# Attention with group norms on one core: when a unit's result is copied out, and unsplit fp32 in the last stage

## The chip, the core and the metric

The kernel runs on one core of a Trainium2 chip. A core has five engines that run their own instruction streams and meet at semaphores: TensorE (PE, matrix products; its weight loads are listed as PEld), VectorE (DVE), ScalarE (ACT), GpSimd (POOL) and SyncE (SP, which here only issues DMA). The metric is the time of one execution on the device, in microseconds.

## The reference

The input x has shape (4, 56, 56, 256), fp32. Two layers follow each other. Cut to what matters:

```python
# layer 0: full attention over the 3136 pixels of an image, 8 heads of 32
qkv = einsum('bhwc,cd->bhwd', gn(x), w_qkv)            # -> q, k, v: 4 x 8 heads x 3136 x 32
attn = softmax(einsum('bnqd,bnkd->bnqk', q * s, k * s))   # s = 32 ** -0.25
x = x + einsum('bhwc,cd->bhwd', einsum('bnqk,bnkd->bnqd', attn, v), w_proj)
# layer 1: along each image row, gates by a sigmoid
y = gn(x)                                              # group norm, 32 groups
f, g, h = y @ Wf + bf, y @ Wg + bg, y @ Wh + bh        # 256 -> 32, 32, 256
x = x + einsum('bhij,bhjo->bhio', sigmoid(einsum('bhik,bhjk->bhij', f, g)), h)
```

## The kernel before

**Three stages.** The first (`part_a`) normalizes x and makes q, k and v. The second (`part_b`) is attention. The third (`last_stage`, names with c_) projects attention's result, adds x, takes the second group norm and does layer 1. Channels lie on the partitions; the 3136 tokens of an image are seven chunks of CW = 448.

**Precision.** An fp32 matmul is two instructions on TensorE for one of a rounded type (fp32r). Where two rounded parts are used instead (`three_passes`, L271 to L273), a product is high x high, high x low and low x high, and each operand must first be split: ScalarE copies it to fp32r (the high part), then GpSimd or VectorE subtracts (the low part).

**The attention stage.** A unit is one chunk of queries of one group of four heads: 4 images x 2 groups x 7 chunks = 56 units. A unit goes over its keys in tiles of 128. 3136 is 24.5 tiles, so two units in a row share one: an even unit has 24 tiles and a tail tile (`score_tails`, L1342) that also holds the next unit's last keys; the odd unit has 24 tiles. Per tile (a step n) the engines do this:

- TensorE: scores of step n (`score_tile`, L1332), then the weighted values of step n - 2 (`weighted_tile`, L1350), which add up over the unit in one PSUM bank, `b_out`. Entering an odd unit, the values of the tail tile are used twice, once for each unit.
- ScalarE: exp of one head (448 columns), then exp of the other three (1344 columns), both at L1590. Scores of step n + 1 wait for the first exponential of step n, and the values of step n for both.
- VectorE: adds of the probabilities for the softmax's sums (L1407 for a unit's first two, L1411 for the rest). GpSimd starts DMA transfers that add one tile and the tail (L1738, L1744) and merge the sums; eight buffers of probabilities form a ring, and tile 7 of a unit needs the buffer that L1738 read.

When a unit's last values are in `b_out`, ScalarE copies them out (`copy_out`, L1417) and only then may TensorE begin the next unit's values. As the values run two steps behind the scores, this falls to the next unit's second tile (kt == LAG - 1 == 1). In ScalarE's order the copy follows both exponentials of that tile.

**The last stage.** It goes over N = 28 chunks, a chunk per step s. The projection and the statistics of chunk s run BEHIND = 9 steps ahead of the second layer's work on chunk n = s - 9. In a step TensorE does, in this order: `f_g(n)`, `scores(n - 1)` (L907), `weighted_h(n - 2)` (L919), `project(s)` while there are chunks, `h_rows(n)`, and `residual(n - 1)` (L875). Of it, project, f_g and h_rows are three_passes. ScalarE does `evacuate_fg` (L975), the high part of the next chunk (L969), the sigmoid (L981), `results` (L988) and the high part of an attention chunk (L964). The two small averages of a group norm (L229, L248) and the sigmoid's input lie in the same PSUM bank, so TensorE waits for the sigmoid before them, once per image.

**Entry of the last stage.** After the last values TensorE runs `first()`, the projection of chunk 0, then the last unit's row sums (`row_sums`, L1392 and L1395), which wait for VectorE's last add; then it leaves the branch of the attention stage and goes into `rest()`. ScalarE splits chunk 0 ahead of the last `copy_out`, and chunks 1 and 2 behind it; GpSimd's low parts (L1021) follow. The loads of attention chunks use AR = 5 slots, and slot n is refilled when chunk n - 5 is split.

Of the kernel before, what the change touches and what calls it, by code (L numbers as in the profile page):

```python
# [32 lines left out]
F32 = mybir.dt.float32  # L33
# [9 lines left out]
CH = C // P  # L43
# [658 lines left out]
def last_stage(nc, ctx, k, B, d, w_proj, Wf, bf, Wg, bg, Wh, bh, out):  # L702
# [4 lines left out]
    SPLITS = 3  # L707
    FIRST = 3
# [3 lines left out]
    ROW, ROWS, QUADS = 64, 8, 2  # L712
# [37 lines left out]
    bias_fg = late("bias_fg", [2 * CK, 1])  # L750
# [41 lines left out]

    def after_last(n, step):

        b, c = divmod(n - step, NC)
        return b if c == NC - 1 and 0 <= b < B else None

    def sync(sp, att_ready):

        def load_att(n):  # L800
            b, c = divmod(n, NC)
            att_ready(n)
            sp.wait_ge(att_split, START + prior(n, AR))
# [9 lines left out]
        def load_rest():  # L813
# [3 lines left out]
            sp.dma_start(bias_fg[0:CK], bf.rearrange("(p a) -> p a", a=1)).then_inc(w_loaded, 16)  # L817
            sp.dma_start(bias_fg[CK:], bg.rearrange("(p a) -> p a", a=1)).then_inc(w_loaded, 16)
# [37 lines left out]
    def tensor(pe):  # L856
        def project(n):
            pe.wait_ge(att_split, START + n + 1)
            for ch in range(CH):
                pe.wait_ge(y_done, START + max(0, 2 * n + ch - 1))  # L860
                ws = slice(ch * P, (ch + 1) * P)
                for g in range(G):
                    last = three_passes(nc, bank_p[ch][:, 0:CW], (wp_high[:, g, ws], wp_low[:, g, ws]),
                                        (att_high[n % SPLITS][:, g, :], att_low[n % SPLITS][:, g, :]),
                                        g == 0, g == G - 1)
# [33 lines left out]
        def scores(n):  # L899
            pe.wait_ge(fg_read, START + 2 * (n + 1))  # L900
# [59 lines left out]
    def scalar(act):  # L960
        def split_att(n):
            act.wait_ge(att_loaded[n % AR], START + 16 * (n // AR + 1))
            act.wait_ge(p_done, START + 2 * prior(n, SPLITS))
            nc.scalar.copy(att_high[n % SPLITS][:], att[:, n % AR]).then_inc(att_split_high, 1)  # L964

# [890 lines left out]
```

## Time and profile before

| | |
|---|---|
| runs, us | 3050.86, 3054.35, 3054.41; median 3054.35 |
| profiled execution, us | 3052.28; its span on the core 3050.2 |
| busy, share of the span | TensorE 96%, VectorE 90%, ScalarE 87%, GpSimd 21% |
| attention, from the first to the last exponential | 303.8 to 2751.4 us |
| mean granted TensorE clock | 0.99 |

The span is the time from the first to the last instruction. The profile times single instructions from its start. Busy shares are averages; where two instructions of an engine overlap, the later one's start counts from before the end of the earlier one, so that starts tell an engine's pace better than lengths. Idle time is put down to the instruction or transfer that released the engine.

### The profile page before, as it was taken

To read this page: it belongs to the slowest core of one execution; us is meant where nothing else is said; L and a number is where in the kernel's file an instruction comes from. 1 tells how busy PE (TensorE), PEld (TensorE's weight loads), DVE (VectorE), ACT (ScalarE), POOL (GpSimd) and SP (SyncE) were. 2 spreads that over 40 slices of the span, in tenths; PEclk is the share of its full clock that TensorE was granted. 3 is DMA by queue.
4 is the path that set the end of the run, shared out by engine and by line. 5 is a ranking of instruction groups with operands and counts; after the bars stand their busy time and mean duration, and the time that the engine had idled before them with its cause. 6 is when DMAs were issued, how large, how long until landed. Compare 5 with 4: busy or idle time off the path is not lost.

```text
span 3050.2 us, 76017 instructions
## 1 busy us (share of the span) xinstructions
PE 2926.3 (96%) x31980; PEld 1386.8 (45%) x31980; DVE 2732.7 (90%) x2012; ACT 2653.3 (87%) x3335; POOL 629.2 (21%) x799
## 2 busy tenths in 40 slices
PE   7998999999999999999999999999999999997999
PEld 6887333333333333333333333333333333335887
DVE  5664899999999999999989999999899999997654
ACT  5655999999998999999989999999899999993444
POOL 2222012221222122212212221222122212214220
PEclk9999999999999999999999999999999999998999
DMA  8789455575557555755575557555755557554532
GB/s 304 298 313 355 118 97 96 98 166 103 98 93 168 100 97 99 162 101 97 97 166 95 97 100 170 98 97 100 167 92 97 101 101 160 95 86 151 152 92 74
DMA packets 164587, 407.96 MB, mean 134 GB/s; under 512 B 23968, under 2 KB 120992, under 8 KB 163232
## 3 DMA queue, kind: packets, MB, share of 16 engines
q0 software_dynamic: 41840, 194.71, 39.3%
q1 hardware_dynamic: 122416, 208.51, 20.1%
q8 instruction: 247, 4.05, 0.6%
q14 instruction: 84, 0.69, 0.1%
HBM read 124.03 MB, written 109.60 MB: 77 GB/s over the span
## 4 chain that ended last, share of the span: by engine, by line
PE 40%; ACT 26%; issue 21%; DVE 7%; DMA 4%; POOL 1%; ACTq 0%; SPq 0%; DVEq 0%; POOLq 0%
ACT b_prob L1590 24%; PE b_out L1350 15%; PE b_scores L1332 13%; DMA b_other<-b_prob 3%; DVE b_other L1411 3%; DVE b_total L1411 3%; PE c_bank L271 2%; PE c_bank L272 2%; PE c_bank L273 2%; PE a_bank L271 1%; PE b_scores L1342 1%; ACT b_prob_tail L1590 1%; POOL a_xn_low L556 1%; PE a_bank L273 1%; PE a_bank L272 1%
## 5 line engine op out<-in xcount | busy, mean ns | idle before, releaser
L1590 ACT ACTIVATE b_prob<-b_scores 128x448 f32<-128x448 f32 (+1 forms) x2688 | 2290.4, 918 | 83.7 <-PE b_scores L1332 48.7
L1350 PE MATMUL b_out<-b_prob,b_v_st 128*32 128x448 f32 x10752 | 1293.3, 552 | 17.6 <-ACT b_att L1417 17.5
L1332 PE MATMUL b_scores<-b_q_st,b_k_st 32*128 32x448 f32 x16128 | 1191.3, 396 | 32.1 <-ACT b_prob L1590 27.0
L1332 PEld LDWEIGHTS b_scores<-b_q_st,b_k_st 32*128 32x128 f32 x16128 | 668.9, 184 | 1035.8 <-ACT b_prob L1590 949.8
L1411 DVE TENSOR_TENSOR b_total<-b_total,b_prob 128x1792 f32<-128x1792 f32 x560 | 1123.0, 2005 | 0.2
L1411 DVE TENSOR_TENSOR b_other<-b_other,b_prob 128x1792 f32<-128x1792 f32 x505 | 1016.0, 2012 | 19.2 <-ACT b_prob L1590 13.4
L1350 PEld LDWEIGHTS b_out<-b_prob,b_v_st 128*32 128x32 f32 x10752 | 217.0, 108 | 435.8 <-issue 402.5
L1759 POOL DMA_DIRECT2D b_total<-b_total x162 | 132.5, 818 | 566.9 <-DMA b_total<-b_other 363.6
L1407 DVE TENSOR_TENSOR b_other<-b_prob 128x1792 f32<-128x1792 f32 x56 | 113.7, 2031 | 46.6 <-ACT b_prob L1590 46.6
L1777 POOL DMA_DIRECT2D b_inv<-inv_scratch x216 | 108.2, 509 | 215.3 <-DMA inv_scratch<-b_inv_few 205.7
L1751 POOL DMA_DIRECT2D b_total<-b_other x55 | 48.9, 890 | 483.1 <-issue 474.0
L975 ACT ACTIVATE c_fg<-c_bank,c_bias_fg 32x448 f32<-32x448 f32 x56 | 35.0, 626 | 121.3 <-PE c_bank L273 120.6
L1738 POOL DMA_DIRECT2D b_other<-b_prob x55 | 49.3, 897 | 411.9 <-DVE b_other L1411 210.2
L1407 DVE TENSOR_TENSOR b_total<-b_prob 128x1792 f32<-128x1792 f32 x56 | 112.5, 2009 | 15.2 <-ACT b_prob L1590 15.2
L616 DVE SCALAR_TENSOR_TENSOR a_parts<-a_bank,a_parts 128x448 fp32r<-128x448 f32 x112 | 69.8, 623 | 62.8 <-ACT a_parts L512 62.8
L1021 POOL TENSOR_TENSOR c_att_low<-c_att,c_att_high 128x896 fp32r<-128x896 f32 x28 | 65.9, 2360 | 149.9 <-ACT c_att_high L964 149.9
L271 PE MATMUL a_bank<-a_xn_high,a_w_high 128*128 128x448 f32 x224 | 86.5, 386 | 10.1 <-POOL a_xn_low L556 9.8
L1077 DVE TENSOR_TENSOR c_yn_low<-c_yn,c_yn_high 128x896 fp32r<-128x896 f32 x28 | 30.6, 1092 | 64.4 <-ACT c_yn_high L969 64.4
L512 ACT ACTIVATE a_parts<-a_bank 128x448 fp32r<-128x448 f32 x112 | 60.9, 544 | 28.7 <-PE a_bank L273 22.1
L272 PE MATMUL a_bank<-a_xn_low,a_w_high 128*128 128x448 f32 x224 | 82.8, 369 | 0.0
L273 PE MATMUL a_bank<-a_xn_high,a_w_low 128*128 128x448 f32 x224 | 82.7, 369 | 0.0
L556 POOL TENSOR_TENSOR a_xn_low<-a_xn,a_xn_high 128x896 fp32r<-128x896 f32 x28 | 59.5, 2126 | 76.9 <-ACT a_xn_high L493 76.9
(153 smaller groups left out, 2256.0 us busy)
## 6 DMA issues: line engine op xcount, KB each, us to landing
b_other<-b_prob POOLq DMA_DIRECT2D x55, 896.0 KB, 7.0
b_total<-b_other POOLq DMA_DIRECT2D x55, 896.0 KB, 6.9
q_scratch<-a_parts SPq DMA_DIRECT2D x56, 448.0 KB, 7.9
k_scratch<-a_parts SPq DMA_DIRECT2D x56, 448.0 KB, 7.7
b_q_st<-q_scratch SPq DMA_DIRECT2D x56, 448.0 KB, 3.6
b_total<-b_prob_tail POOLq DMA_DIRECT2D x55, 448.0 KB, 9.7
b_total<-b_total POOLq DMA_DIRECT2D x54, 448.0 KB, 4.7
a_x_in<-in_x SPq DMA_DIRECT2D x28, 448.0 KB, 8.7
```

The lines of the kernel that those rows point to most:

```text
L271: nc.tensor.matmul(out, lh, rh, start=first, stop=False)
L272: nc.tensor.matmul(out, lh, rl, start=False, stop=False)
L273: return nc.tensor.matmul(out, ll, rh, start=False, stop=last)
L556: nc.gpsimd.tensor_tensor(xn_low[:, :, s], xn[:, c % XR], xn_high[:, :, s].bitcast(F32), ALU.subtract) \
L616: v.scalar_tensor_tensor(out=parts[:, n, 1, :], in0=bank_q[i % 3][:, 0:CW], scalar=SCALE, in1=parts[:, n, 0, :].bitcast(F32), op0=ALU.mult ...
L1332: last = nc.tensor.matmul(scores[:, bank_of(side, h), 0:CW], k_st[g][ks][rows, cols], q_st[rows, slot, qs, :], start=n == 0, stop=n == len ...
L1350: last = nc.tensor.matmul(out_ps[h * HD:(h + 1) * HD, 0:CW], v_st[g][:, of, h * HD:(h + 1) * HD], probs[:, h, :], start=first, stop=done)
L1407: nc.vector.tensor_tensor(out, prob[:, ring(kt - 1)], prob[:, ring(kt)], ALU.add).then_inc(added, 1)
L1411: nc.vector.tensor_tensor(out, out, prob[:, ring(kt)], ALU.add).then_inc(added, 1)
L1590: nc.scalar.activation(into[:, to, :], scores[:, of, 0:CW], ACT.Exp, bias=-SHIFT).then_inc(exps, 1)
L1759: pool.dma_start(total[0:rows, u % 3], total[rows:2 * rows, u % 3], accum_op=ALU.add).then_inc(folded, 16)
L1777: pool.dma_start(inv[h * HD:(h + 1) * HD, :], d["inv"][u, h:h + 1].broadcast_to([HD, CW])) \
```

## The change

There are three parts.

1. In the attention stage, ScalarE's `copy_out` of the unit before moves ahead of the three-head exponential of the unit's second tile: it now stands between that tile's two exponentials.
2. In the last stage, the first WHOLE = 2 chunks of attention's result are projected from unsplit fp32. Their splits fall away, those of chunks 2, 3 and 4 take their places in the order, and the waits that free buffers are renumbered.
3. f and g of all 28 chunks are made from unsplit fp32: four matmuls of 224 columns for six of 448, the two halves of a chunk on partitions 0 to 63 and 64 to 127 of the bank. ScalarE evacuates them with four instructions instead of two, for which the biases are loaded twice. f_g waits for the normalized chunk alone; the wait for its split goes to h_rows, and VectorE's norm, which overwrites the chunk, gets a wait for f_g.

```diff
+    WHOLE = 2
@@
+    def freed_splits(n):
+        return n - SPLITS + 1 if n - SPLITS >= WHOLE else 0
@@ load_att
-            sp.wait_ge(att_split, START + prior(n, AR))
+            if WHOLE <= n - AR:
+                sp.wait_ge(att_split, START + n - AR - WHOLE + 1)
+            elif n >= AR:
+                sp.wait_ge(p_done, START + 2 * (n - AR + 1))
@@ load_rest
-            sp.dma_start(bias_fg[0:CK], bf.rearrange("(p a) -> p a", a=1)).then_inc(w_loaded, 16)
-            sp.dma_start(bias_fg[CK:], bg.rearrange("(p a) -> p a", a=1)).then_inc(w_loaded, 16)
+            for half in range(2):
+                for j, of in enumerate((bf, bg)):
+                    sp.dma_start(bias_fg[(2 * half + j) * CK:(2 * half + j + 1) * CK],
+                                 of.rearrange("(p a) -> p a", a=1)).then_inc(w_loaded, 16)
@@ project
-            pe.wait_ge(att_split, START + n + 1)
+            if n < WHOLE:
+                pe.wait_ge(att_loaded[n], START + 16)
+            else:
+                pe.wait_ge(att_split, START + n - WHOLE + 1)
...
+                    if n < WHOLE:
+                        last = nc.tensor.matmul(bank_p[ch][:, 0:CW], wp_all[:, g, ws], att[:, n, g, :],
+                                                start=g == 0, stop=g == G - 1)
@@ f_g
-            pe.wait_ge(yn_split, START + n + 1)
-            pe.wait_ge(fg_read, START + 2 * n)
-            for ch in range(CH):
-                last = three_passes(nc, bank_fg[0:2 * CK, 0:CW], (w_high[:, ch, 0:FG], w_low[:, ch, 0:FG]),
-                                    (yn_high[:, n % HR, ch, :, 0:SIDE], yn_low[:, n % HR, ch, :, 0:SIDE]),
-                                    ch == 0, ch == CH - 1)
+            pe.wait_ge(normed, START + CH * (n + 1))
+            pe.wait_ge(fg_read, START + 4 * n)
+            for ch in range(CH):
+                for half in range(2):
+                    last = nc.tensor.matmul(bank_fg[half * 2 * CK:(half + 1) * 2 * CK, 0:HALF], w_all[:, ch, 0:FG],
+                                            yn[:, n % 2, ch, half * ROWS // 2:(half + 1) * ROWS // 2, :],
+                                            start=ch == 0, stop=ch == CH - 1)
@@ h_rows
+            pe.wait_ge(yn_split, START + n + 1)
@@ tensor: first and rest
-            pe.wait_ge(wp_split, START + 2)
+            pe.wait_ge(wp_loaded, START + 16)
             project(0)
         def rest(banks_free):
+            pe.wait_ge(wp_split, START + 2)
@@ evacuate_fg
-            for j in range(2):
-                nc.scalar.activation(fg[:, n % 2, j, 0:CW], bank_fg[j * CK:(j + 1) * CK, 0:CW], ACT.Identity,
-                                     bias=bias_fg[j * CK:(j + 1) * CK, :]).then_inc(fg_read, 1)
+            for half in range(2):
+                for j in range(2):
+                    rows = slice((2 * half + j) * CK, (2 * half + j + 1) * CK)
+                    nc.scalar.activation(fg[:, n % 2, j, half * HALF:(half + 1) * HALF], bank_fg[rows, 0:HALF],
+                                         ACT.Identity, bias=bias_fg[rows, :]).then_inc(fg_read, 1)
@@ scalar: first and second
-            split_att(0)
+            split_att(WHOLE)
...
-            split_att(1)
-            split_att(2)
+            split_att(WHOLE + 1)
+            split_att(WHOLE + 2)
@@ vector: norm
+            dve.wait_ge(fg_done, START + prior(n, 2))
@@ part_b, scalar: fast
-                    exp(into, slice(3 * (n % 2), 3 * (n % 2) + 3), slice(1, HG))
                     if u and kt == LAG - 1:
                         copy_out(act, nc.scalar.copy, u - 1, (u - 1) % 2, (u - 1) // 2, NK + first_step(u))
+                    exp(into, slice(3 * (n % 2), 3 * (n % 2) + 3), slice(1, HG))
```

## Rows read from the trace of the kernel before

**Rows 1.** A pair of units, by engine; busy us and instructions of each
```profile
2625.19:2711.39 86.20, 84.91 (x1004) 32.98 (x1000) 84.13 (x48) 84.19 (x101) 18.06 (x26) 1.00 0.56 95
```

**Rows 2.** Waits of the attention stage, 400 to 2740 us: total, times, longest
```profile
PE b_out L1350 <- ACT b_att L1417: 34.6, 53, 0.8
ACT b_prob L1590 <- DMA b_other<-b_prob: 27.0, 15, 5.4
```

**Rows 3.** Timeline into an odd unit, TensorE then ScalarE: start, length, idle before
```profile
2709.66 0.96 PE L1350 MATMUL b_out<-b_prob_tail,b_v_st 128*32 128x448 f32 x8
2712.07 0.96 PE L1350 MATMUL b_out<-b_prob_tail,b_v_st 128*32 128x448 f32 x8 [0.65 <-ACT b_att L1417]
2712.82 0.96 PE L1350 MATMUL b_out<-b_prob,b_v_st 128*32 128x448 f32 x8
2713.72 0.47 PE L1332 MATMUL b_scores<-b_q_st,b_k_st 32*128 32x448 f32 x4
...
2710.22 1.29 ACT L1590 ACTIVATE b_prob<-b_scores 128x1344 f32<-128x1344 f32 x1
2711.39 0.54 ACT L1417 COPY b_att<-b_out 128x448 f32<-128x448 f32 x1
2711.80 0.58 ACT L1590 ACTIVATE b_prob<-b_scores 128x448 f32<-128x448 f32 x1
```

**Rows 4.** Timeline of TensorE into an even unit
```profile
2665.78 0.96 PE L1350 MATMUL b_out<-b_prob,b_v_st 128*32 128x448 f32 x8
...
2668.19 0.96 PE L1350 MATMUL b_out<-b_prob,b_v_st 128*32 128x448 f32 x8 [0.65 <-ACT b_att L1417]
2669.08 0.47 PE L1332 MATMUL b_scores<-b_q_st,b_k_st 32*128 32x448 f32 x4
```

**Rows 5.** Two stretches of the last stage, by engine, columns as in rows 1
```profile
2860.00:2910.00 50.00, 50.00 (x442) 42.90 (x442) 30.61 (x54) 22.95 (x37) 12.85 (x6) 1.00 0.48 141
2985.00:3040.00 55.00, 55.00 (x570) 45.35 (x570) 25.06 (x40) 27.30 (x47) 0.69 (x1) 1.00 0.23 70
```

**Rows 6.** The last copy of the stage, TensorE and ScalarE
```profile
2751.45 0.96 PE L1350 MATMUL b_out<-b_prob,b_v_st 128*32 128x448 f32 x8 [0.19 <-ACT b_prob L1590]
...
2752.53 0.53 ACT L1417 COPY b_att<-b_out 128x448 f32<-128x448 f32 x1 [0.17 <-PE b_out L1350]
```

**Rows 7.** Timelines of ScalarE and TensorE after a long wait
```profile
927.54 1.73 ACT L1590 ACTIVATE b_prob<-b_scores 128x448 f32<-128x448 f32 x2 [4.59 <-DMA b_other<-b_prob]
...
928.14 0.68 PE L1332 MATMUL b_scores<-b_q_st,b_k_st 32*128 32x448 f32 x8 [4.38 <-ACT b_prob L1590]
```

**Rows 8.** Timeline of VectorE, first adds of two units
```profile
2670.92 2.01 DVE L1407 TENSOR_TENSOR b_total<-b_prob 128x1792 f32<-128x1792 f32 x1
...
2713.50 2.01 DVE L1407 TENSOR_TENSOR b_total<-b_prob 128x1792 f32<-128x1792 f32 x1
```

**Rows 9.** Entry of the last stage: TensorE, VectorE, and a stretch with its PEclk
```profile
2761.19 0.71 PE L271 MATMUL c_bank<-c_att_high,c_wp_high 128*128 128x448 f32 x1 [8.78 <-issue]
...
2765.59 0.96 PE L1392 MATMUL b_scores<-b_total,ones 128*32 128x448 f32 x8
...
2757.14 2.01 DVE L1411 TENSOR_TENSOR b_other<-b_other,b_prob 128x1792 f32<-128x1792 f32 x1
...
2754.90:2765.10 10.20, 3.91 (x11) 3.51 (x12) 4.88 (x4) 0.00 (x0) 10.20 (x3) 0.50 0.16 47
```

**Rows 10.** Around f and g: timelines, and one group by form (count, busy, mean ns)
```profile
2864.51 0.44 PE L271 MATMUL c_bank<-c_yn_high,c_w_high 128*64 128x448 f32 x1
...
2865.89 0.67 PE L907 MATMUL c_bank<-c_fg 32*64 32x56 f32 x16
...
2912.03 1.28 ACT L975 ACTIVATE c_fg<-c_bank,c_bias_fg 32x448 f32<-32x448 f32 x2 [4.79 <-PE c_bank L273]
...
2914.71 0.38 PE L229 MATMUL c_bank<-c_moments,group_avg 128*128 128x2 f32 x2 [1.09 <-ACT c_weights L981]
...
L271 PEld LDWEIGHTS c_bank<-c_yn_high,c_w_high 128*64 128x64 f32 x10 | 1.4, 135 | 0.4
```

More of the change, by code:

```diff
@@ L749, in last_stage @@
     w_low = late("w_low", [P, CH, FG + C], F32R)
-    bias_fg = late("bias_fg", [2 * CK, 1])
+    bias_fg = late("bias_fg", [4 * CK, 1])
     bias_h = late("bias_h", [P, 2, C])
@@ L857, in project @@
         def project(n):
-            pe.wait_ge(att_split, START + n + 1)
+            if n < WHOLE:
+                pe.wait_ge(att_loaded[n], START + 16)
+            else:
+                pe.wait_ge(att_split, START + n - WHOLE + 1)
+            part = (n - WHOLE) % SPLITS
             for ch in range(CH):
@@ L862, in project @@
                 for g in range(G):
-                    last = three_passes(nc, bank_p[ch][:, 0:CW], (wp_high[:, g, ws], wp_low[:, g, ws]),
-                                        (att_high[n % SPLITS][:, g, :], att_low[n % SPLITS][:, g, :]),
-                                        g == 0, g == G - 1)
+                    if n < WHOLE:
+                        last = nc.tensor.matmul(bank_p[ch][:, 0:CW], wp_all[:, g, ws], att[:, n, g, :],
+                                                start=g == 0, stop=g == G - 1)
+                    else:
+                        last = three_passes(nc, bank_p[ch][:, 0:CW], (wp_high[:, g, ws], wp_low[:, g, ws]),
+                                            (att_high[part][:, g, :], att_low[part][:, g, :]),
+                                            g == 0, g == G - 1)
                 last.then_inc(p_done, 1)
@@ L899, in scores @@
         def scores(n):
-            pe.wait_ge(fg_read, START + 2 * (n + 1))
+            pe.wait_ge(fg_read, START + 4 * (n + 1))
             pe.wait_ge(sig_done, START + n)
@@ L962, in split_att @@
             act.wait_ge(att_loaded[n % AR], START + 16 * (n // AR + 1))
-            act.wait_ge(p_done, START + 2 * prior(n, SPLITS))
-            nc.scalar.copy(att_high[n % SPLITS][:], att[:, n % AR]).then_inc(att_split_high, 1)
+            act.wait_ge(p_done, START + 2 * freed_splits(n))
+            nc.scalar.copy(att_high[(n - WHOLE) % SPLITS][:], att[:, n % AR]).then_inc(att_split_high, 1)
         def split_yn(n):
@@ L1004, in rest @@
                 if s == 6:
-                    act.wait_ge(w_loaded, START + 16 * 7)
+                    act.wait_ge(w_loaded, START + 16 * 9)
                     nc.scalar.copy(w_high[:], w_all[:]).then_inc(w_split, 1)
@@ L1012, in rest @@
                     results(n - 2)
-                if 2 <= s < N - 1:
+                if WHOLE + SPLITS <= s + 1 < N:
                     split_att(s + 1)
@@ L1019, in split_att @@
         def split_att(n):
-            pool.wait_ge(att_split_high, START + n + 1)
-            nc.gpsimd.tensor_tensor(att_low[n % SPLITS][:], att[:, n % AR], att_high[n % SPLITS][:].bitcast(F32),
+            part = (n - WHOLE) % SPLITS
+            pool.wait_ge(att_split_high, START + n - WHOLE + 1)
+            nc.gpsimd.tensor_tensor(att_low[part][:], att[:, n % AR], att_high[part][:].bitcast(F32),
                                     ALU.subtract).then_inc(att_split, 1)
@@ L1030, in rest @@
         def rest():
-            split_att(0)
+            split_att(WHOLE)
             for s in range(N + BEHIND):
@@ L1035, in rest @@
                     gn[b % 2].rstd(pool, b // 2)
-                if s + 1 < N:
+                if WHOLE < s + 1 < N:
                     split_att(s + 1)
```

2 lines of the change are left out of this document (1 added, 1 removed).

## The prediction

> **What bounds the kernel now.** I read the page first, then the waits of the attention stage, then timelines of its unit changes and of the last stage. In a pair of attention units TensorE is busy 84.91 of 86.20 us, VectorE 84.13, ScalarE 84.19 [rows 1]: three engines near their limit. TensorE has the least left, 1.3 us, and this is one hole per unit: the first values product waits for ScalarE's copy of the unit before, 34.6 us in 53 cases, 0.65 each [rows 2, 3, 4]. ScalarE has a little slack in every tile: the copy, ready long before, follows a 1344-wide exponential after 1.17 us (2710.22 to 2711.39) though that lasts 1.29 [rows 3]. So TensorE sets the pace. It does in the last stage too: busy 50.00 of 50.00 us and 55.00 of 55.00 [rows 5].
>
> **The moved copy, into an odd unit** (after a unit that ended on the tail tile) [rows 3]. The old unit's last values product starts at 2709.66. At the stage's end, with ScalarE idle, the copy starts 1.08 us after such a product (2751.45 to 2752.53) [rows 6], so it could start at 2710.74. It stands behind tile 1's second exponential instead and starts at 2711.39; TensorE's product follows 0.68 later, at 2712.07, after a hole of 0.65, so TensorE was free at 2711.42. In the new order the copy starts at 2710.74 and the product at 2711.42: the hole is gone. The price is ScalarE's: tile 1's second exponential waits. An exponential follows a copy after 0.41 (2711.39 to 2711.80), which gives 2711.15 instead of 2710.22, and tile 2's first exponential 1.17 later, 2712.32. Scores of tile 3 need that one: after a long stall scores began 0.60 after its start (927.54 to 928.14) [rows 7], so 2712.92. TensorE comes to them only at 2711.42 + 1.65 = 2713.07 (it takes 1.65 now, 2712.07 to 2713.72), and they start there. Queued behind the waiting copy are that exponential and all later ones; tile 1's values need it ended (2711.15 + 1.29 = 2712.44) and TensorE wants them 0.8 after 2713.07; VectorE's first add needs it too, and starts at 2713.50 anyway, its queue being full [rows 8]. Gain: 0.65 us.
>
> **Into an even unit** [rows 4]. The last product starts at 2665.78. The copy now starts at 2666.86, tile 1's second exponential at 2667.27, tile 2's first at 2668.44. TensorE's product moves from 2668.19 to 2667.54 and is done 0.89 later, 2668.43, but tile 3's scores then wait for ScalarE: 2668.44 + 0.60 = 2669.04, against 2669.08 now. Gain: 0.0. The difference: entering an odd unit TensorE has two products to do (tail and tile 0), which cover ScalarE's delay; here it has one. Bounds: nothing, or the whole 0.65 of the hole if ScalarE's delay costs nothing, or a loss of 0.14 if the copy starts 0.17 after the product's end, as [rows 6] list it, and the exponential only when the copy's 0.54 are over (2666.91, 2667.45, 2668.62, 2669.22).
>
> The copies number 55, 28 into odd units and 27 into even. What can eat the gain is VectorE: from the first add of an even unit (2670.92) to that of the next odd one (2713.50) it runs 42.58 us [rows 8], without room; twice that is 85.16, and the pair takes 86.20, so 1.0 us per pair is free and 0.65 of it is used. The other is the merge transfer that tile 7's exponential waits for, 27.0 us in 15 cases [rows 2]: where it waits anyway, the gain goes into the wait. As 15 of 55 units do, I strike out four of the 28. Sum 24 x 0.65 = 15.6 us; bounds 28 x 0.65 = 18, and 15.6 - 27 x 0.14 = 11.8.
>
> **Entry of the last stage** [rows 9]. Now ScalarE splits chunk 0, GpSimd subtracts beside VectorE's adds, and TensorE stands 8.78 us until 2761.19; then its products run with a granted clock of 0.50, the 1.2 GHz level, until 2765.1, and the row sums start at 2765.59. Afterwards chunk 0 goes unsplit, at once: four matmuls, each two instructions of 0.375 (an unsplit product of 448 columns takes 0.75, 2712.07 to 2712.82 [rows 3]), 3.0 us, hidden under VectorE's last adds. The row sums wait for these: 2757.14 + 2.01 = 2759.15, which is 6.4 us earlier. Chunk 1 costs 3.0 instead of the 2.5 of twelve split instructions at 0.2, on the path: 5.9. Its followers keep up: the splits of chunks 2 to 4 take the places of 0 to 2, and the loads into freed slots wait for products or sums that are as much earlier. Two more bias loads on the SP queue stand ahead of the weights' split, which is used several chunks later; if that cover were gone they would cost some 1 us, once. But TensorE stands again, from 2755.4 to 2759.2, and after the present stand the clock was low for 10.2 us. If it falls again, row sums and chunk 1 run partly at half pace, 3 to 4 us, and 2 are left. I take 3.5; bounds 2 and 6.
>
> **f and g, 28 chunks.** Removed: six instructions of 448 columns, 1.38 us on TensorE's path (2864.51 to 2865.89) [rows 10]. Added: four matmuls of 224 columns in eight instructions, on two column tiles. The nearest row is the values product: four matmuls on four column tiles, all 128 rows, unsplit, in two rounds that take 0.75 us, or 0.90 with the change to scores (2712.82 to 2713.72) [rows 3]. With half the columns and two such products: 0.38 + 0.45, and I take 0.86 for wider tiles. Saved 0.52. Bounds for the cost: 0.75, and 8 x 0.20 + 0.1 = 1.7 if the tiles do not overlap (224 columns unsplit are as long as 448 split: 0.375 against 0.2 at the same width). ScalarE's evacuation becomes four instructions of 224 columns, each between half and all of the present 0.64 (two take 1.28 [rows 10]); with 0.46 it is 0.6 us more per round. It lies beside TensorE, since ScalarE is busy 23 of 50 us and 27 of 55 there [rows 5]. Not hidden are the three rounds that open an image's averages: TensorE stands there 1.09 us for the sigmoid [rows 10], which follows the evacuation, and comes no sooner than now. So 25 x 0.52 = 13.0 us. The norm's new wait, for f and g two chunks back, is met a round before.
>
> One rule speaks against this. The Trainium skill, "TensorE: Matmul & The Clock Gate", part 3, says that a weight load overlaps running matmuls only where the row groups differ. Both halves use all rows, so by it the eight instructions would run in turn. The values product has the same shape of conflict and its eight instructions take 0.75, so the trace does not agree.
>
> **Sum**: 15.6 + 3.5 + 13.0 = 32.1 us. The profiled execution took 3052.28 (span 3050.2), 2.1 below the median 3054.35. On the one this gives 3020.2, on the other 3022. I count over 0.2% (6 us) as a change.
>
> **Rivals.**
> - The whole hole closes at every entry; then VectorE's 1.0 per pair is the bound, 28 us, total 44.5: 3010. For it: the hole is as large at even entries. Against: there scores depend on ScalarE. 8%.
> - The copy's wait blocks ScalarE and attention wins nothing: this needs a copy that starts 0.4 us later than assumed. Left are 16.5: 3038. 13%.
> - Four evacuations of 0.64 push ScalarE's copies of z past the residual that waits for them, and f and g's gain is lost: 19 left, 3035. 8%.
> - f and g's tiles run in turn, 1.7 against 1.38: 28 x 0.32 = 9 lost, 3044. 15%.
> - The other sign: in turn, with each weight load (0.135 [rows 10]) exposed too, 8 x 0.335 + 0.1 = 2.8, 1.4 more per chunk, 39 us; total 20 slower, 3074. It decides from 2.06 us per chunk on. Against: today's loads lie under matmuls. 4%.
> - Nothing measurable, the gains being swallowed by longer waits for merges: 2%.
>
> The forecast itself has 50%, own range 3016 to 3029. The range over the cases is 3010 to 3045. Faster 0.93, same 0.03, slower 0.04.
>
> **What would show it.** TensorE's wait for the copy near 0 at both entries, and scores of tile 3 in even units waiting some 0.6 for ScalarE; pairs of 85.55 us; VectorE idle 0.65 less per pair; waits for merges not above 30; row sums starting 6.4 us earlier against the end of attention; f and g 0.86. I am wrong if even entries lose, if f and g take over 1.38, or if the clock is low at this stage for longer than the present 10 us.

## The result, and the profile after

The changed kernel takes 3023.3 us, the median of four runs (3019.7 to 3026.7), against 3052.6 for four runs of the kernel before beside them: ratio 0.9905, 95% interval 0.9888 to 0.9922, so 29 us less, between 24 and 34. Its profiled execution took 3019.7, 32.6 less than that of before. The forecast was 3022.

In the spans the 32.6 us divide like this: 2.3 before the first exponential, where no code differs (in the other executions below the first exponential starts at 300.1 to 303.9 us, so this is no gain of the change); 18.9 between the first and the last exponential of attention (2447.56 to 2428.71); 11.4 from there to the end (298.79 to 287.42). The sum had 0, 15.6 and 16.5. The total is near the forecast, its parts are not: attention gave more than was counted in this one execution, f and g much less.

**Attention.** Timeline into an odd unit after the change, TensorE and ScalarE:

```profile
2688.80 0.96 PE L1375 MATMUL b_out<-b_prob_tail,b_v_st 128*32 128x448 f32 x8
2689.69 0.88 PE L1357 MATMUL b_scores<-b_q_st,b_k_st 32*128 32x448 f32 x12
2689.88 0.53 ACT L1442 COPY b_att<-b_out 128x448 f32<-128x448 f32 x1 [0.41 <-PE b_out L1375]
2690.31 7.95 ACT L1615 ACTIVATE b_prob<-b_scores 128x1344 f32<-128x1344 f32 x9
2690.56 0.96 PE L1375 MATMUL b_out<-b_prob_tail,b_v_st 128*32 128x448 f32 x8
2691.31 0.96 PE L1375 MATMUL b_out<-b_prob,b_v_st 128*32 128x448 f32 x8
2692.20 0.88 PE L1357 MATMUL b_scores<-b_q_st,b_k_st 32*128 32x448 f32 x12
```

And into an even one:

```profile
2644.94 0.96 PE L1375 MATMUL b_out<-b_prob,b_v_st 128*32 128x448 f32 x8
2645.83 0.89 PE L1357 MATMUL b_scores<-b_q_st,b_k_st 32*128 32x448 f32 x12
2646.02 0.53 ACT L1442 COPY b_att<-b_out 128x448 f32<-128x448 f32 x1 [0.42 <-PE b_out L1375]
2646.45 6.67 ACT L1615 ACTIVATE b_prob<-b_scores 128x1344 f32<-128x1344 f32 x8
2646.70 0.96 PE L1375 MATMUL b_out<-b_prob,b_v_st 128*32 128x448 f32 x8
2648.23 0.88 PE L1357 MATMUL b_scores<-b_q_st,b_k_st 32*128 32x448 f32 x12 [0.58 <-ACT b_prob L1615]
```

These answer to [rows 3, 4]. At both entries the copy starts 1.08 us after the old unit's last product (2688.80 to 2689.88, 2644.94 to 2646.02). The product behind it starts 0.68 after the copy and has no idle time ahead of it any more. Into the odd unit nothing else waits. Into the even one the next scores stand 0.58 for ScalarE: the hole has moved one step on.

The waits of the stage (in the same manner as [rows 2]) and a pair of units (as [rows 1]):

```profile
PE b_scores L1357 <- ACT b_prob L1615: 39.6, 41, 5.4
ACT b_prob L1615 <- DMA b_other<-b_prob: 24.6, 13, 5.6
ACT b_att L1442 <- PE b_out L1375: 22.0, 53, 0.4
```
```profile
2604.36:2689.88 85.52, 84.94 (x1004) 32.99 (x1004) 84.02 (x48) 84.10 (x100) 18.04 (x26) 1.00 0.56 96
```

The wait of the products for the copy, 34.6 us, is gone; the copy itself now waits 0.4 at each entry, 22.0 in 53. The pair at the same place takes 85.52 instead of 86.20.

**Entry of the last stage**, which answers to [rows 9]:

```profile
2730.27 0.96 PE L1375 MATMUL b_out<-b_prob,b_v_st 128*32 128x448 f32 x8 [0.19 <-ACT b_prob L1615]
2731.16 3.27 PE L878 MATMUL c_bank<-c_att,c_wp_all 128*128 128x448 f32 x8
...
2735.63 2.01 DVE L1436 TENSOR_TENSOR b_other<-b_other,b_prob 128x1792 f32<-128x1792 f32 x1
...
2737.69 0.96 PE L1417 MATMUL b_scores<-b_total,ones 128*32 128x448 f32 x8 [3.26 <-DVE b_other L1436]
...
2741.31 3.25 PE L878 MATMUL c_bank<-c_att,c_wp_all 128*128 128x448 f32 x8 [1.16 <-issue]
```

Chunk 0 runs under VectorE's last adds at the full clock, and the row sums start as soon as the adds end (2735.63 + 2.01 = 2737.64). The granted clock fell to the 1.2 GHz level all the same, only later: for 3.4 us from 2752.9 and 10.2 us from 2766.5. Before the change it was down for 10.2 from 2754.9, across chunk 0's products and up to just before the row sums, and 10.2 from 2792.4.

**f and g**, one round of the last stage, which answers to [rows 10], and below it the product that stands at an image's boundary, and ScalarE's evacuation:

```profile
2845.31 1.04 PE L893 MATMUL c_bank<-ident,c_y 128*128 128x128 f32 x8
2846.27 0.98 PE L903 MATMUL c_bank<-c_yn,c_w_all 128*64 128x224 f32 x8
2847.18 0.68 PE L927 MATMUL c_bank<-c_fg 32*64 32x56 f32 x16
2847.79 1.09 PE L939 MATMUL c_bank<-c_h_sb,c_weights 56*56 56x256 f32 x16
...
2886.13 0.59 PE L229 MATMUL c_bank<-c_moments,group_avg 128*128 128x2 f32 x2 [1.66 <-ACT c_weights L1004]
...
2904.27 1.83 ACT L998 ACTIVATE c_fg<-c_bank,c_bias_fg 32x224 f32<-32x224 f32 x4 [3.92 <-PE c_bank L903]
```

f and g take 0.91 us (2846.27 to 2847.18; 1.38 before). But the step ahead of them, from the residual's transposes to the first product of f and g, takes 0.96, and before it took 0.79:

```profile
2863.72 1.04 PE L875 MATMUL c_bank<-ident,c_y 128*128 128x128 f32 x8
2864.51 0.44 PE L271 MATMUL c_bank<-c_yn_high,c_w_high 128*64 128x448 f32 x1
```

A round takes 8.91 instead of 9.21.

### The profile page after: what moved, and what is told of

Read it like the earlier page. It is cut to its first block, busy times and chain, and to the rows that moved or that the text cites. A ratio compares the mean times of both kernels' runs of the same rounds, so it can differ in the third digit from the quotient of the medians.

```text
span 3017.6 us, 76217 instructions
## 1 busy us (share of the span) xinstructions
PE 2914.8 (97%) x32028; PEld 1375.0 (46%) x32028; DVE 2731.2 (91%) x2012; ACT 2663.9 (88%) x3389; POOL 624.3 (21%) x797
## 4 chain that ended last, share of the span: by engine, by line
PE 71%; issue 13%; ACT 5%; DVE 5%; DMA 5%; POOL 1%; ACTq 0%; SPq 0%; POOLq 0%; DVEq 0%
PE b_out L1375 31%; PE b_scores L1357 27%; ACT b_prob L1615 5%; DMA b_other<-b_prob 4%; DVE b_total L1436 2%; PE c_bank L271 2%; DVE b_other L1436 2%; PE c_bank L273 2%; PE c_bank L272 2%; PE b_scores L1367 1%; PE a_bank L271 1%; POOL a_xn_low L556 1%; PE a_bank L273 1%; PE a_bank L272 1%; PE c_bank L903 1%
## 5 line engine op out<-in xcount | busy, mean ns | idle before, releaser
L998 ACT ACTIVATE c_fg<-c_bank,c_bias_fg 32x224 f32<-32x224 f32 x112 | 49.3, 440 | 100.8 <-PE c_bank L903 98.7
```

## Experiments

All were timed in five rounds beside the kernel before; ratios are to it. Line numbers of different kernels differ by a few.

**The three parts alone.** In the copy's part only this is changed:

```
+                    if u and kt == LAG - 1:
+                        copy_out(act, nc.scalar.copy, u - 1, ...)
                     exp(into, slice(3 * (n % 2), 3 * (n % 2) + 3), slice(1, HG))
-                    if u and kt == LAG - 1:
-                        copy_out(act, nc.scalar.copy, u - 1, ...)
```

> The kernel before with part 1 alone, the copy between the two exponentials. Theory (the hole closes at odd entries, 0.65 us each, and at even entries the wait moves to tile 3's scores): 15 to 19 us faster than before, pairs of units of 85.4 to 85.5 us against 86.1, and in even units scores of tile 3 waiting 0.5 to 0.6 us for ScalarE. Rival (the whole hole closes): 28 us or more. Rival (ScalarE is blocked): within 3 us of before.

Measured: 3036.3 us, ratio 0.9949 (0.9937 to 0.9962), so 15.6 less. f and g alone:

```
-            for ch in range(CH):
-                last = three_passes(nc, bank_fg[0:2 * CK, 0:CW], ...)
+            for ch in range(CH):
+                for half in range(2):
+                    last = nc.tensor.matmul(bank_fg[half * 2 * CK:(half + 1) * 2 * CK, 0:HALF], ...)
```

> The kernel before with part 3 alone, f and g unsplit on two column tiles. Theory now, from the trace of the changed kernel (f and g take 0.91 us for 1.38, but TensorE's step from the residual to them grows by 0.17): rounds of 8.91 and 6.47 us for 9.21 and 6.76, 6 to 8 us faster. Rival, the price of my prediction (0.52 a round): 13 us faster. Rival (the gain in the changed kernel came from the entry): no change.

Measured: 3046.16, ratio 0.9986 (0.9977 to 0.9995), 4.3 less. Rounds take 8.91 us in its trace too, and the price of the prediction, 13 us, is outside the interval (1.5 to 7.0). The first two chunks from unsplit fp32, alone:

```
+                    if n < WHOLE:
+                        last = nc.tensor.matmul(bank_p[ch][:, 0:CW], wp_all[:, g, ws], att[:, n, g, :], ...)
+                    else:
                         last = three_passes(...)
```

> The kernel before with part 2 alone, the first two chunks projected unsplit. Theory: the row sums start 6.4 us earlier against the end of attention, and 5 to 6 us stay if the clock is full at the row sums, 2 if it is low there. Rival (what follows waits for splits or loads): 0 to 1 us.

Measured: 3048.55, ratio 0.9988 (0.9980 to 0.9997), 3.7 less. In the trace the row sums start 7.8 us after the last exponential instead of 14.2, the 6.4 of the prediction. The first residual comes 62.1 us after it; in three kernels without this part it came after 64.7, 63.5 and 64.1. Here the clock did fall over the row sums, and they and the first of chunk 1 ran at the 1.2 GHz level (columns as in [rows 1]):

```profile
2755.40:2762.20 6.80, 5.69 (x26) 1.63 (x27) 3.27 (x6) 0.53 (x1) 6.80 (x3) 0.50 0.33 101
```

From the start of the row sums to chunk 2 it took 7.94 us (2756.51 to 2764.45), and in the changed kernel, at the full clock, 6.36 (2737.69 to 2744.05): the clock cost 1.6 there.

The three add up to 23.6 against 29 (24 to 34) for the whole. The sum of three measurements is itself uncertain by some 5, so this gap shows nothing. The copy's term is what was counted, the entry's too, that of f and g is a third to a half of it.

**Which entries carry the gain.** The changed kernel with the copy early at one kind of entry only:

```
-                    if u and kt == LAG - 1:
+                    if u and kt == LAG - 1 and u % 2 == 1:
                         copy_out(act, nc.scalar.copy, u - 1, ...)
                     exp(into, slice(3 * (n % 2), 3 * (n % 2) + 3), slice(1, HG))
+                    if u and kt == LAG - 1 and u % 2 != 1:
+                        copy_out(act, nc.scalar.copy, u - 1, ...)
```

> The changed kernel, but the copy stands between the exponentials only on entering an odd unit; on entering an even unit it stands behind the second one, as before. My account (an odd entry gains its hole of 0.65 us, an even one gains nothing because the scores of tile 3 then wait for ScalarE): the same time as the changed kernel within 1 us, 3023, and pairs of 85.4. Rival (both entries carry the gain, or the early copy on entering an even unit makes room that the odd one uses): 3030 or more, pairs of 85.8.

> The other half alone: the copy between the exponentials only on entering an even unit. My account: the 18 us of the attention stage are all gone, so 3041, pairs of 86.1 to 86.2, and the wait of the products for the copy is back at odd entries, 0.65 each in 27 of them. Rival (both entries carry the gain): about 3032, pairs of 85.8.

Measured: odd only 3026.99, ratio 0.9918 (0.9904 to 0.9931); even only 3044.05, ratio 0.9969 (0.9959 to 0.9979). From copy to copy an undisturbed pair takes 41.61 + 43.83 = 85.44 us in the changed kernel, 85.44 with the odd entries alone, and 86.10 with the even ones alone, which is the 86.11 of before (42.27 + 43.84). So an odd entry is worth its 0.65 and an even one nothing, as argued from the delay of ScalarE. The totals of both kernels are 3 to 4 us above what was expected of them; the stalls treated below grew in both. The waits of the even-only kernel show the hole back at the odd entries, 26 of them:

```profile
PE b_out L1375 <- ACT b_att L1442: 16.7, 26, 0.7
```

**Can the even entries be had?** The three-head exponential of tile 1 cut in two, one head ahead of the copy and two behind it:

```
                     if u and kt == LAG - 1:
+                        nc.scalar.activation(into[:, 1:2, :], scores[:, 3 * (n % 2):3 * (n % 2) + 1, 0:CW], ...)
                         copy_out(act, nc.scalar.copy, u - 1, ...)
-                    exp(into, slice(3 * (n % 2), 3 * (n % 2) + 3), slice(1, HG))
+                        exp(into, slice(3 * (n % 2) + 1, 3 * (n % 2) + 3), slice(2, HG))
+                    else:
+                        exp(into, slice(3 * (n % 2), 3 * (n % 2) + 3), slice(1, HG))
```

> The changed kernel, and in a unit's second tile the three-head exponential is cut in two: one head before the copy, two heads behind it. Theory (at even entries ScalarE idles 0.4 to 0.5 us before the copy, and its delay is what tile 3's scores wait for): ScalarE does 448 columns in that idle time, tile 2's first exponential starts 0.39 us earlier, 27 even entries win up to 0.39 us, but VectorE's 85.16 us for a pair (85.44 now) allows only 0.28, so 7 to 8 us faster than the changed kernel, some 37 faster than before. Rival (what bounds even entries is TensorE or the transfer): no change against the changed kernel, 29 to 30 faster than before. Rival (VectorE is no bound): 10 us faster than the changed kernel.

Measured: 3026.74, ratio 0.9919 (0.9906 to 0.9931): no gain. The undisturbed even units did fall, 43.83 to 43.49. The stage still took 2434.5 us, and ScalarE now waited 15 us longer for the transfers that add one tile (b_other<-b_prob, one in each unit; called merges here):

```profile
ACT b_prob L1615 <- DMA b_other<-b_prob: 39.6, 24, 6.7
```

To see what gives such gains back I took the intervals from copy to copy and divided each kernel's into the undisturbed length, times the number of units, and the excess over it:

```
                              55 undisturbed   excess    units with    last exp. end
                              intervals, us    of all    over 0.3 us   - first start
before                        2367.5           32.6      13            2447.6
f and g alone                 2367.0           33.6      14            2448.4
entry alone                   2367.0           33.2      12            2447.6
changed                       2348.5           33.2      15            2428.7
copy alone                    2348.6           39.9      14            2435.5
f, g on one tile (below)      2348.3           42.6      13            2438.2
even entries only             2366.2           38.6      15            2452.9
odd entries only              2349.2           38.0      15            2434.4
exponential cut               2339.4           47.7      18            2434.5
smaller add (below)           2348.4           12.9       6            2408.1
both                          2338.4           21.7       8            2407.5
```

The new order is worth 19 us of undisturbed time, 0.66 at each of 28 odd entries and some 0.02 at the even ones. In the profiled executions of the other kernels with the same attention code, 7 to 10 of it went into longer stalls; in that of the changed kernel itself the stalls did not grow, and its attention gained the whole 18.9. The timed runs of the copy alone, 15.6 (12 to 19), lie between. Some 20 us of excess lie at the three image changes, much of the rest at units in the middle of an image, and ScalarE waits for a merge there. Keys are loaded at these times, by the same DMA engines. The merge issued between 1200 and 1240 us, beside such loads (KB, us from issue to landing), in the changed kernel:

```profile
b_other<-b_prob POOLq DMA_DIRECT2D x1, 896.0 KB, 8.7
```

and the kernel with f and g on one tile, whose attention is the same code:

```profile
b_other<-b_prob POOLq DMA_DIRECT2D x1, 896.0 KB, 11.2
```

The median in the whole stage is 7.0. ScalarE waited 1.18 us for this transfer in the one and 3.74 in the other.

TensorE's clock has a part in the excess too. The pair of units around this merge, in the changed kernel and in the one with f and g on one tile (columns as in [rows 1]):

```profile
1212.88:1300.82 87.94, 85.10 (x1004) 32.95 (x1004) 85.58 (x49) 83.91 (x101) 18.06 (x26) 1.00 0.72 155
1212.43:1304.42 91.99, 87.78 (x1004) 33.77 (x1004) 86.47 (x50) 84.32 (x100) 18.06 (x26) 0.96 0.67 148
```

TensorE stood 0.97 us for its next scores in the first and 3.53 in the second. There the granted clock fell to the 1.2 GHz level for 6.8 us, from 1226.2, and 2.7 of the 4.1 us that this pair took longer are longer busy time of TensorE. From the first copy to the last the clock was low for 20.5 us before the change and as long after it, 27.3 with the copy alone and 30.7 with f and g on one tile, always around such stalls. So a longer stall can cost twice, once as waiting and once as slow products.

**Is VectorE behind the stalls?** The same two kernels with VectorE's add of tile 5 made for one head of four. The row sums lack those terms, in both.

```
-            nc.vector.tensor_tensor(out, out, prob[:, ring(kt)], ALU.add)...
+            heads = slice(0, 1) if kt == 5 else slice(0, HG)
+            nc.vector.tensor_tensor(out[:, heads], out[:, heads], prob[:, ring(kt), heads], ALU.add)...
```

> The changed kernel, with one of VectorE's adds in each unit (that of tile 5) made for one head of four instead of all four: the row sums lack those terms. VectorE has some 1.5 us less to do in a unit. If VectorE has no part in the pace of the changed attention stage, which my account says (TensorE has, with one wait of 0.6 us for ScalarE at even entries): steady pairs stay at 85.43, and only the stalls at merges may shrink, so 0 to 6 us less than 3023. Rival (VectorE is the bound of the steady pairs): pairs of 84.9 or less, 14 us less.

> The kernel with the three-head exponential of tile 1 cut in two around the copy, with the same smaller add (row sums lack those terms). In the run without it the even units fell from 43.83 to 43.5 but the waits for merge transfers rose from 13 to 24 and the total did not move. If VectorE's queue was what gave the gain back, the pairs are 85.0 throughout here, the waits for merges are fewer, and it is 9 us faster than the kernel with the smaller add alone. Rival (the merge transfers themselves are the limit, by their length on the queue): the waits stay above 30 us and the total is that of the kernel with the smaller add alone.

Measured: 3003.05, ratio 0.9838 (0.9825 to 0.9852), and 3002.4, ratio 0.9833 (0.9818 to 0.9848). Neither account held in full. An undisturbed pair of units is unchanged, with VectorE 2.5 us less busy in it, 1.3 in each unit. The same pair from copy to copy, in the changed kernel and with the smaller add:

```profile
1736.07:1821.51 85.44, 84.86 (x1004) 32.97 (x1005) 84.98 (x49) 84.02 (x100) 18.03 (x26) 1.00 0.58 101
1724.51:1809.95 85.44, 84.86 (x1004) 32.88 (x1004) 82.45 (x49) 84.01 (x101) 18.04 (x27) 1.00 0.58 101
```

So VectorE does not set the pace of an undisturbed pair. But the excess fell from 33 or more to 12.9, and the waits for merges with it:

```profile
PE b_scores L1357 <- ACT b_prob L1616: 24.7, 32, 3.0
ACT b_prob L1616 <- DMA b_other<-b_prob: 9.8, 5, 3.2
```

That is 20 us less, from 1.3 us in each unit: with 0.5 us of idle time in a pair VectorE stays behind long after a stall, and a late add makes the next merge late. What GpSimd waits for before it starts a merge shows this, in the changed kernel and with the smaller add: VectorE's add in 45 cases of 53, and then ScalarE's exponential in 49.

```profile
POOL b_other L1763 <- DVE b_other L1436: 313.6, 45, 10.8
POOL b_other L1764 <- ACT b_prob L1616: 311.4, 49, 9.1
```

Shorter stalls also keep the clock up: it was low for 3.4 us of attention here against 20.5, and in the units with over 0.3 us of excess TensorE is busy 1.8 us longer than in undisturbed ones against 6.7. So some 5 of the 20 us are the clock's. The second pair of kernels shows that this is not all: with the exponential cut, undisturbed time fell by 10 us once more, and 9 came back as excess although VectorE had room. The growth sits at the image changes (8.6 us of excess there without the cut, 14.3 with it). With the cut the clock was low for 13.7 us, and TensorE's longer busy time there, 5.9 us against 1.8, is some 4 of the 9. The rest I take for the merges beside the loads of keys, but no run takes these loads away, so that stays argued.

**Where f and g lose 0.17.** First, both halves on one tile of 448 columns:

```
-                for half in range(2):
-                    last = nc.tensor.matmul(bank_fg[half * 2 * CK:(half + 1) * 2 * CK, 0:HALF], ...)
+                last = nc.tensor.matmul(bank_fg[0:2 * CK, 0:CW], w_all[:, ch, 0:FG], yn[:, n % 2, ch], ...)
```

> The changed kernel, with f and g unsplit on one tile of 448 columns: four instructions of 448 columns, evacuated in two activations as before the change. This tells two things. If the two column tiles really overlap (my account), f and g take 4 x 0.375 = 1.5 to 1.6 us here against 0.91; if they had run in turn they would take the same here. If the 0.17 us that were lost between the residual and f and g come from the change of column tiling, they are gone here, and the step from the residual to f and g is 0.79 again. Sum: a round of 8.91 + 0.65 - 0.17 = 9.4 us, so 25 x 0.48 = 12 us slower than the changed kernel: 3035. Rival (the 0.17 us belong to the switch from split to unsplit fp32, whatever the tiles): the step stays at 0.96, the round is 9.55 and the kernel 3039.

Measured: 3043.21, ratio 0.9964 (0.9951 to 0.9978), 18 slower than the changed kernel by the ratios.

```profile
2850.55 1.04 PE L893 MATMUL c_bank<-ident,c_y 128*128 128x128 f32 x8
2851.52 1.72 PE L902 MATMUL c_bank<-c_yn,c_w_all 128*64 128x448 f32 x4
2853.16 0.67 PE L925 MATMUL c_bank<-c_fg 32*64 32x56 f32 x16
```

f and g take 1.64 on one tile and 0.91 on two: the column tiles overlap. The step ahead is still 0.97 and not 0.79, so using two tiles is not what costs 0.17, and the account that the expectation took for its own is out. A round takes 9.65, 0.74 more; 28 of these are 20.7 us, and the last stage took 308.0 instead of 287.4. Then the order was changed: the residual behind f and g in every round, or f and g behind the scores.

```
                 if 0 <= n < N:
                     f_g(n)
+                if 0 <= n - 2 < N:
+                    residual(n - 2)
...
-                if 0 <= n - 1 < N:
-                    residual(n - 1)
```

> The changed kernel, but in a round of the last stage the residual's transposes come after f and g instead of ahead of them, so that f and g follow the split products of h, and the scores follow the transposes. It asks where the 0.17 us are lost that f and g cost beside their own 0.91 (the run on one tile has shown that the column tiles are not the cause: there the step was 0.97 too). Theory A: the first weight load of unsplit fp32 waits 0.20 us only behind the transposes. Then it is gone here, a round is 8.74 instead of 8.91, and the three rounds at an image's boundary gain up to 0.8 us each, as the residual now stands ahead of their wait: 25 x 0.17 + 2 = 6 us less than the changed kernel, 3017. Theory B: any switch from a split product or a transpose to unsplit fp32 costs the same 0.20 us: rounds of 8.9, and only the boundaries gain: 3021.

> The changed kernel with f and g behind the scores of the chunk before, which are unsplit fp32 themselves. Theory C: only the change between split and unsplit costs the 0.20 us, in whichever product comes first after the transposes. Then it moves to the scores and the rounds stay at 8.9; the scores' wait for the evacuation is unchanged. Theory A (behind transposes only, and only for a weight load of 128 rows): 8.74, 4 us less than the changed kernel. At an image's boundary f and g now come behind the scores' wait, which may cost up to 0.9 us three times. So 3023 by C, 3021 by A.

Measured: 3025.99, ratio 0.9917 (0.9903 to 0.9930), rounds of 9.06; and 3029.33, ratio 0.9929 (0.9915 to 0.9942), rounds of 8.91. The second lost at the image boundaries, as f and g now stand behind the scores' wait: these rounds took 13.03, 11.47 and 10.41 us there and 10.84, 12.35 and 8.43 in the changed kernel. In it the step of 0.96 is now that from the residual to the scores:

```profile
2851.89 1.04 PE L893 MATMUL c_bank<-ident,c_y 128*128 128x128 f32 x8
2852.85 0.68 PE L927 MATMUL c_bank<-c_fg 32*64 32x56 f32 x16
2853.46 0.98 PE L903 MATMUL c_bank<-c_yn,c_w_all 128*64 128x224 f32 x8
2854.37 1.09 PE L939 MATMUL c_bank<-c_h_sb,c_weights 56*56 56x256 f32 x16
```

The weight loads of the traces tell more. This is the time from the start of the last product of one group to the start of the first weight load of the next:

```
split h -> transposes                0.02     transposes -> split f, g (before)    0.00
transposes -> f, g on two tiles      0.20     transposes -> f, g on one tile       0.20
transposes -> scores                 0.20     split h -> f, g on two tiles         0.21
f, g on two tiles -> transposes      0.28     f, g on two tiles -> scores          0.28
f, g on two tiles -> weighted h      0.28     scores -> f, g on two tiles          0.15
```

Where it isn't near 0, the load waits until about the end of the last product (a transpose is shown with 0.27, of f and g 0.35, of the scores 0.22, each 0.07 more). The last run made f and g of chunk 11 alone on the whole array, with 128 columns of weights, and moved the residual behind f and g at image boundaries only:

```
+                if n == WIDE:
+                    last = nc.tensor.matmul(bank_fg[0:P, 0:CW], w_all[:, ch, 0:P], yn[:, n % 2, ch], ...)
+                    continue
...
-                if 0 <= n - 1 < N:
+                if 0 <= n - 1 < N and after_last(s + 1, 2) is None:
                     residual(n - 1)
```

> The changed kernel with two things that the trace tells apart. First, a candidate for a better version: only at the three image boundaries of the last stage the residual is moved behind f and g, where TensorE waits anyway. With the residual behind f and g in every round these three rounds took 10.1, 10.1 and 7.7 us instead of 10.8, 12.35 and 8.4, while each of the others took 0.15 more. Expected: the three shorter by 3.7 us together, the others as in the changed kernel. Second, f and g of chunk 11 alone are made on the whole array: unsplit, with 128 columns of weights (64 of them not used) on all 448 columns of the chunk. That asks what the 0.20 us of standing ahead of f and g belong to. Theory T (the shape of the tile: transposes and the split products run on the whole array, and the first weight load for another shape waits for the end of the last product): the step from the residual to f and g of this chunk is 0.79, as before the change, since the shape stays, and the stand comes ahead of the scores. Theory D (unsplit fp32 with a weight load after anything else): 0.97 there too. This chunk costs 0.5 to 0.7 more. Sum 3.1 us less than the changed kernel, 3020, hardly more than can be told from no change.

Measured: 3027.96, ratio 0.9919 (0.9900 to 0.9937). Chunk 11:

```profile
2880.34 1.04 PE L894 MATMUL c_bank<-ident,c_y 128*128 128x128 f32 x8
2881.22 1.67 PE L904 MATMUL c_bank<-c_yn,c_w_all 128*128 128x448 f32 x4
2882.82 0.67 PE L932 MATMUL c_bank<-c_fg 32*64 32x56 f32 x16
```

Its first weight load starts 0.001 us after the last transpose instead of 0.20. Unsplit fp32 is the same in both, so it is the shape of the tile that costs: theory T. It is one chunk of one execution, beside 23 rounds of the other kind that all have 0.20. The step is 0.88 and not the 0.79 that was expected; a weight load of 128 columns is 0.190 long and one of 64 is 0.136, which may be why. The round took 9.49, 0.16 less than with f and g on one tile of 64 columns, so nothing came back later. The boundaries gave little: two rounds around each took 20.07, 20.06 and 15.15 us against 19.87, 21.38 and 15.01. With the residual behind f and g in every round they take 19.15, 19.18 and 14.27, but then each other round takes 0.15 more, since one more change of shape stands in it. None of these versions beats the changed kernel by anything that can be told.

## Why the prediction came out as it did

**Attention: right.** Gain at odd entries 0.65 (0.66 measured), at even entries 0.0 (0.02), the pair 85.55 (85.52 at the same place, 85.44 undisturbed). The product follows the copy after 0.68 at both, the exponential after 0.43 (0.41 taken), and the scores of tile 3 wait for ScalarE in even units and not in odd ones. Striking out four of 28 entries for the merges came to 15.6, and the copy alone measured 15.6 (12 to 19). That the two agree to the tenth is luck: the reason given is right in kind, but the gain is not lost entry by entry: it goes into longer stalls at a few units, between 0 and 10 us of them from one execution to the next. A part of this is TensorE's clock, low for 20.5 to 30.7 us of the stage, which the prediction weighed at the entry of the last stage only.

**Entry: right in its sum.** Row sums 6.7 earlier against the end of attention in the changed kernel and 6.4 in the entry alone (6.4 forecast), two bias loads that cost nothing that shows, 3.7 measured (0.9 to 6.1) for 3.5. The eight instructions of an unsplit chunk start 0.376 apart, as forecast (the 3.25 in the row runs to the end of the last one). The clock fell again. In the entry alone it fell where it was forecast, over the row sums and the first of chunk 1, and cost 1.6 there instead of 3 to 4. In the changed kernel it fell only 15 and 29 us after the row sums began; what it costs there could not be parted from the differences between executions, in which the first residual comes 58 to 63 us after attention.

**f and g: the term that missed.** 13.0 was counted, 4.3 (1.5 to 7.0) measured with this part alone, and 6.3 by the trace: the first residual to the last take 227.9 before and 221.6 after. Two terms were mis-sized:

- "Saved 0.52" a round. f and g themselves take 0.91, as near to the 0.86 taken as could be asked. The first weight load of before started with the last transpose, and that cover was not priced: afterwards it waits 0.20, and the step ahead is 0.17 longer. Left are 0.30. The same cost is in [rows 3]: the values products take 0.75 in a row and 0.90 when the scores, with another tile, come next. I added 0.1 for the way out of f and g and nothing for the way in.
- The three rounds at image boundaries, taken at 0, cost 0.25 each. The evacuation went from 1.28 to 1.83, TensorE's wait there from 1.09 to 1.66, and f and g end only 0.30 sooner. "Comes no sooner than now" should have been: comes 0.25 later. These rounds differ by up to 1.5 us between executions of one stage (10.6 or 12.1 us before the change), so this figure compares 10.59, 12.14 and 8.15 with 10.84, 12.35 and 8.43; f and g alone had 10.88, 12.37 and 8.43.

Between the first and the last residual lie 26 rounds: 23 x 0.30 - 3 x 0.25 = 6.15, and the trace shows 6.3.

The rule on tiles that was weighed, that a weight load overlaps running products only where row groups differ (the Trainium skill, "TensorE: Matmul & The Clock Gate", part 3), was rightly set aside: with all rows in both, two column tiles take 0.91 and one 1.64, and the loads of f and g start 0.002 us after a product has. The rule that would have pointed to the lost 0.17 is in the Trainium skill, "TensorEngine Tiling (Array Packing)", Key Properties: changing the tiling mode, not just the tile, drains the engine. The trace agrees, with the 0.15 to 0.28 us of the table above. It does not come from the form that the profile shows alone: the split f and g of before are listed as 128*64 too and had no such wait. That they run on the whole array whatever the width of their weights would fit; no run tests it.

**The total** of 3022 was met more closely than its terms deserve. f and g gave 7 to 9 less than counted, and the parts add up to 23.6 (give or take 5), while the whole measured 29 (24 to 34). In the profiled execution attention gave 3.3 more than its term, the way to the first residual 5.1 for 3.5, and 2.3 came ahead of the first exponential, where nothing was changed; that these made up for f and g is luck. Four kernels in whose traces nothing was won or lost on balance against the changed one (odd entries alone, the exponential cut, the two with a moved residual) came out at ratios of 0.9917 to 0.9919, some 25 us under before. Between 24 and 29 is the better figure for what was forecast as 32; which of the two the changed kernel is nearer to, these runs don't tell, as the stalls of attention differ by 7 to 10 us between executions.

**The rivals.** That the whole hole closes is out (even entries give 0.02). That the copy blocks ScalarE is out, and so is that the evacuation delays the residual: there is no wait of that kind in the rounds. Tiles in turn, with weight loads exposed or not: out, 0.91. That nothing can be measured is out too.

## What to carry to other kernels

A wait taken off an engine's path is worth what the next dependent work lets it be: follow the delayed engine to the instruction that needs it, for each kind of iteration apart (here odd and even units), and expect part of the gain to come back as stalls where a second resource, here VectorE's queue and the merges, has no room. When products are moved to smaller tiles, price the weight load at both ends of the group: on the same shape it lies under the product before, on another it waits until that product is nearly over. Test the parts singly; a total that agrees can hide one term at half its size.

## What the runs showed of the hardware

- Between groups of products on different tile shapes the first weight load started 0.15 to 0.47 us after the start of the last product (scores 0.15, transposes 0.20, f and g 0.28 on two tiles and 0.47 on one), each time its length less 0.07; between groups on the whole array 0.00 to 0.02, split or unsplit.
- Unsplit fp32 on two column tiles, 224 columns each and all 128 rows: 0.91 us for eight instructions. The same work on one tile of 448 columns: 1.64 for four.
- 1.3 us less of VectorE's busy time in a unit, 3% of it, did nothing for undisturbed pairs and took 20 us off the run, all of it at stalls.
- Around the stalls of attention the granted clock fell to the 1.2 GHz level for 3.4 or 6.8 us. TensorE, for the same products, was busy 1.4 to 1.6 us longer in a unit with 3.4 such us and 1.4 to 2.8 in one with 6.8.
- One merge of 896 KB landed after 8.7 us in one execution and 11.2 in another beside the loads of keys, against a median of 7.0.
